# Down products of the last stage taken inner block by inner block, with PSUM banks that go round from group to group

### What is the reference?

```python
cls_tokens = x[:, :NCLS]           # NCLS = 6
patch_tokens = x[:, NCLS:]
patch_out = _gelu(patch_tokens @ moe0_W1 + moe0_b1) @ moe0_W2 + moe0_b2     # 192 -> 768 -> 192
...
h = h + _L1_ffn_ref(_layernorm(h, axis=-1), ...)
```

### What does the change do?

The down products take the inner blocks as the outer loop, in the order in which the GELUs produce them: for each pair k, wait for its two GELUs, then for both blocks of the pair four matmuls, one for each tile. The outputs of all four tiles are so finished only by the last pair, and TensorE signals them once, by 2. The three pairs of banks (2 and 3, 4 and 5, 6 and 7) go round: in group g the up products of pair k lie in pair (g + k) mod 3, and the down products go to pair g mod 3, which is that of the group's first pair of up products. All five engine programs of the stage are written out group by group in place of the loops.

```diff
@@ sync, gpsimd, scalar, vector: loops written out
-                    with sp.Fori(0, NG) as g:
+                    for g in range(0, NG):
-                    with g.Fori(0, NG) as _g:
+                    for _g in range(0, NG):
-                    with act.Fori(0, NG - 1) as _g:
-                        gelus()
+                    for g in range(NG - 1):
+                        gelus(g)
                         group()
-                    with v.Fori(1, NG - 1) as g:
+                    for g in range(1, NG - 1):
                         norms(g + 1)
                         keep_class_tokens(g + 1)
                         outputs(g)
@@ gelus(g)
-                                act.activation(hT[:, W * m:W * m + W], ps[2 + (2 * k + i + 2) % MT][:], ACT.Gelu,
+                                act.activation(hT[:, W * m:W * m + W], ps[2 + 2 * ((g + k) % TRIO) + i][:], ACT.Gelu,
@@ outputs(g)
-                            own(v.tensor_tensor(o, ps[2 + j // 2][:, D * (j % 2):D * (j % 2) + D], self.r("moe0_b2"), ALU.add))
+                            own(v.tensor_tensor(o, ps[2 + 2 * (g % TRIO) + j // 2][:, D * (j % 2):D * (j % 2) + D], self.r("moe0_b2"), ALU.add))
@@ up(g)
-                            if not first and k == TRIO - 1:
+                            bank = 2 + 2 * ((g + k) % TRIO)
+                            if g and k == TRIO - 1:
                                 pe.wait_ge(S["y_in"], 2)
                                 pe.sem_inc(S["y_in"], -2)
@@ down
-                    def down():
-                        for j in range(GRP):
-                            for m in range(MT):
-                                last = pe.matmul(ps[2 + j // 2][:, D * (j % 2):D * (j % 2) + D], hT[:, W * m + P * j:W * m + P * j + P],
-                                                 self.w_down[:, D * m:D * m + D], start=(m == 0), stop=(m == MT - 1))
-                            if j % 2:
-                                last.then_inc(S["y_ps"], 1)
+                    def down(g):
+                        for k in range(TRIO):
+                            pe.wait_ge(S["h_in"], 2)
+                            pe.sem_inc(S["h_in"], -2)
+                            for i in range(2):
+                                m = TRIO * i + k
+                                for j in range(GRP):
+                                    last = pe.matmul(ps[2 + 2 * (g % TRIO) + j // 2][:, D * (j % 2):D * (j % 2) + D],
+                                                     hT[:, W * m + P * j:W * m + P * j + P], self.w_down[:, D * m:D * m + D],
+                                                     start=(k + i == 0 and j % 2 == 0), stop=(k + i == TRIO), skip_group_check=True)
+                        last.then_inc(S["y_ps"], GRP // 2)
@@ order of the groups
-                        pe.wait_ge(S["h_in"], MT)
-                        pe.sem_inc(S["h_in"], -MT)
-                        down()
-                        if more:
+                        down(g)
+                        if g + 1 < NG:
                             turned()
-                            up()
+                            up(g + 1)
```

More of the change, by code:

```diff
@@ L2005, in group, with gelus @@
                         last.then_inc(S["zT_in"], 1)
-                    def gelus():
+                    def gelus(g):
                         for k in range(TRIO):
@@ L2012, in gelus @@
                                 m = TRIO * i + k
-                                act.activation(hT[:, W * m:W * m + W], ps[2 + (2 * k + i + 2) % MT][:], ACT.Gelu,
+                                act.activation(hT[:, W * m:W * m + W], ps[2 + 2 * ((g + k) % TRIO) + i][:], ACT.Gelu,
                                                bias=self.w_up[:, F + HF + m:F + HF + m + 1]).then_inc(S["h_in"], 1)
                     group()
-                    with act.Fori(0, NG - 1) as _g:
-                        gelus()
+                    for g in range(NG - 1):
+                        gelus(g)
                         group()
-                    gelus()
+                    gelus(NG - 1)
                     act.wait_ge(S["gates_m"], 1)
@@ L2142, in turn, with up @@
                         last.then_inc(S["zT_ps"], 1)
-                    def up(first=False):
+                    def up(g):
                         for k in range(TRIO):
-                            if not first and k == TRIO - 1:
+                            bank = 2 + 2 * ((g + k) % TRIO)
+                            if g and k == TRIO - 1:
                                 pe.wait_ge(S["y_in"], 2)
@@ L2150, in up @@
                                 m = TRIO * i + k
-                                pe.matmul(ps[2 + (2 * k + i + 2) % MT][:], self.w_up[:, P * m:P * m + P], zT[:, W * i:W * i + W],
+                                pe.matmul(ps[bank + i][:], self.w_up[:, P * m:P * m + P], zT[:, W * i:W * i + W],
                                           start=True, stop=False)
@@ L2154, in up @@
                                 rows = slice(64 * (1 - i), 64 * (1 - i) + 64)
-                                last = pe.matmul(ps[2 + (2 * k + i + 2) % MT][:], self.w_up[rows, F + P * k:F + P * k + P],
+                                last = pe.matmul(ps[bank + i][:], self.w_up[rows, F + P * k:F + P * k + P],
                                                  zT[rows, W * (1 - i):W * (2 - i)], start=False, stop=True)
@@ L2163, in turned @@
                         pe.sem_inc(S["zT_free"], 1)
-                    def down():
-                        for j in range(GRP):
-                            for m in range(MT):
-                                last = pe.matmul(ps[2 + j // 2][:, D * (j % 2):D * (j % 2) + D], hT[:, W * m + P * j:W * m + P * j + P],
-                                                 self.w_down[:, D * m:D * m + D], start=(m == 0), stop=(m == MT - 1))
-                            if j % 2:
-                                last.then_inc(S["y_ps"], 1)
+                    def down(g):
[9 more added lines that the diff above has]
+                        last.then_inc(S["y_ps"], GRP // 2)
                     turn()
                     turned()
-                    up(first=True)
-                    def step(more=True):
-                        if more:
+                    up(0)
+                    for g in range(NG):
+                        if g + 1 < NG:
                             pe.wait_ge(S["zc_ready"], 1)
@@ L2181, in step @@
                             turn()
-                        pe.wait_ge(S["h_in"], MT)
-                        pe.sem_inc(S["h_in"], -MT)
-                        down()
-                        if more:
+                        down(g)
+                        if g + 1 < NG:
                             turned()
-                            up()
-                    with pe.Fori(0, NG - 1) as _g:
-                        step()
-                    step(more=False)
+                            up(g + 1)
                     pe.wait_ge(T["cls_loaded"], 48)
```

### What does the profiler show before the change?

One profiled execution on the slowest core, in us unless ns is written; L12 is line 12 of the kernel. 1 busy time (PEld: TensorE's weight loads), 2 busy tenths in 40 slices (PEclk: granted clock), 3 DMA queues, 4 the chain that ended last, 5 costly groups with the idle time before them and its releaser, 6 DMA issues. The chain is left out here.

```text
span 3423.2 us, 99102 instructions
## 1 busy us (share of the span) xinstructions
PE 3200.1 (93%) x35492; PEld 2506.7 (73%) x35493; DVE 1987.2 (58%) x6033; ACT 1536.0 (45%) x4954; POOL 1135.3 (33%) x1503
## 2 busy tenths in 40 slices
PE   3999999999999999958899999689999999988998
PEld 2888888888888888747788888556666666645667
DVE  2666666666666666545544444337777777753332
ACT  1444444444444444412333333236777777752222
POOL 1223333333333333256600000037666666630000
PEclk9999999999999999979999999769999999989999
DMA  6000000000000000056511111110000000001000
GB/s 131 8 11 18 18 18 18 18 18 18 17 17 18 18 18 18 13 112 37 47 41 40 41 40 41 35 70 22 17 18 18 18 18 18 18 3 17 22 19 20
DMA packets 88238, 96.65 MB, mean 28 GB/s; under 512 B 25294, under 2 KB 80352, under 8 KB 87391
## 3 DMA queue, kind: packets, MB, share of 16 engines
q0 software_dynamic: 21600, 36.28, 6.6%
q1 hardware_dynamic: 66272, 55.42, 5.9%
HBM read 56.97 MB, written 33.82 MB: 27 GB/s over the span
## 5 line engine op out<-in xcount | busy, mean ns | idle before, releaser
L1204 ACT ACTIVATE hT<-bank,wb 128x128 f32<-128x128 f32 x816 | 225.8, 375 | 461.5 <-ACTq L1200 461.5
L1633 DVE TENSOR_REDUCE nm<-bank 128x3 f32<-128x384 f32 x512 | 261.5, 553 | 138.1 <-PE bank L1772 138.1
L1454 POOL DMA_INDIRECT yrow<-yslots,yrows x128 | 140.5, 1098 | 539.4 <-POOLq L1339 498.7
L1314 PE MATMUL bank<-shared,hT 128*128 x1632 | 301.5, 335 | 1.6 <-issue 1.0
L106 POOL TENSOR_TENSOR ln_ve<-ln_mv,consts 128x1 f32<-128x1 f32 x192 | 36.1, 188 | 775.0 <-POOLq L105 775.0
L1314 PEld LDWEIGHTS bank<-shared,hT 128*128 128x128 f32 x1632 | 261.5, 190 | 18.8 <-issue 3.7
L485 ACT ACTIVATE shared<-bank,nmax 128x128 f32<-128x128 f32 x768 | 269.5, 398 | 3.1 <-ACTq L482 2.5
L1510 ACT ACTIVATE ex<-bank 128x384 f32<-128x384 f32 x512 | 224.0, 495 | 77.9 <-PE bank L1784 77.9
L1772 PE MATMUL bank<-ke,qp 32*128 32x384 f32 x1024 | 241.6, 547 | 8.7 <-DVE nm L1633 1.3
L1784 PE MATMUL bank<-shared,kp 32*128 32x384 f32 x1024 | 239.2, 542 | 0.8 <-ACT ex L1510 0.8
L1297 PE MATMUL bank<-zT,wb 128*128 128x128 f32 x1632 | 214.2, 282 | 9.4 <-PEq L1291 6.1
(11 more groups left out here) (332 smaller groups left out, 7471.9 us busy)
## 6 DMA issues: line engine op xcount, KB each, us to landing
zt<-zslots SPq DMA_DIRECT2D x136, 96.0 KB, 1.9
yslots<-yt SPq DMA_DIRECT2D x136, 96.0 KB, 1.6
out<-ob SPq DMA_DIRECT2D x16, 366.0 KB
shared<-in_moe_w SPq DMA_DIRECT2D x1, 4608.0 KB, 15.4
moe_w<-in_a SPq DMA_DIRECT2D x1, 2910.0 KB
shared<-in_a SPq DMA_DIRECT2D x1, 2880.0 KB
moe_w<-in_moe_w SPq DMA_DIRECT2D x2, 1152.0 KB
zslots<-zrow,slot_ids POOLq DMA_INDIRECT x128, 2.4
```

The costliest lines, as they stand in the source:

```text
L1204: last = act.activation(hT[p][:, P * m:P * m + P], ps[2 * p + i][:, P * k:P * k + P], ACT.Gelu_apprx_tanh, bias=wb[p][:, F + HF + m:F + HF ...
L1314: last = pe.matmul(ps[4 + p][:, 0:D], hT[p][:, P * m:P * m + P], w2[:, bass.ds(e * (MT * D) + m * D, D)], start=(m == 0), stop=(m == MT - 1))
L1633: v.tensor_reduce(out=nm[x % 2][:, at:at + 3], in_=ps[i][:, 0:N3].rearrange("p (n j) -> p n j", j=P), op=ALU.max, axis=AX, negate=True).th ...
```

### What were the times without the change?

| | before |
|---|---|
| median of 3 runs (range) | 3424.23 us (3423.35 to 3427.08) |
| profiled execution: its own time | 3424.99 us |
| profiled execution: span | 3423.2 us |
| busy over the span: TensorE, VectorE, ScalarE, GpSimd | 3200.1, 1987.2, 1536.0, 1135.3 us |
| last stage: first to last work | 3080 to 3423 us of the span |
| 3120 to 3370 us: TensorE, VectorE, ScalarE busy | 242.74, 83.97, 63.96 of 250 us |
| 3120 to 3370 us: granted TensorE clock | 1.00 |

### What did the forecast say?

The prediction took TensorE to bound the last stage and summed 3424.2 - 9.3 + 1.5 + 0.9 = 3417.3 us, stated as 3417.6 since small waits tend to add. The range was 3412.5 to 3424.5 us.

### Faster or slower?

Change in run time: -0.3%.

| | before | after |
|---|---|---|
| median (range) of nine runs each | 3424.23 us (3420.13 to 3427.08) | 3413.91 us (3409.31 to 3416.03) |
| profiled execution: span | 3423.2 us | 3414.0 us |
| last stage, from TensorE's first turn to the last DMA issue | 333.98 us | 325.81 us |
| granted TensorE clock, mean | 0.971 | 0.972 |

The ratio is 0.997, 95% interval 0.9961 to 0.9979: the kernel became 7.2 to 13.4 us faster. In the profiled executions 8.17 us of the 9.2 us lie in the last stage. The rest lies ahead of it, where the two kernels have the same code.

The account below looks back on a forecast made before the run.

Parts of the forecast that it names:

- The waits removed: Last stage, ahead of the down products: TensorE's waits for the last GELU go, 9.3 us gained in all.
- The late turn: Last stage, TensorE's turn: VectorE's later norms make it wait some 0.11 us in fourteen groups, 1.5 us lost.
- The tail: End of the last stage: class gates follow the outputs 2.0 us later, ScalarE's slack is 1.1, 0.9 us lost.
- The way to the other side: VectorE, last stage: writing out doesn't shorten its chain; turn 1.0 us late in fourteen groups, about 3430 us.

### Why was the prediction right in its mechanism, and off in its sizes?

The main cause of the gain is that the down products no longer wait for the last pair of GELUs. With that wait alone put back into the changed kernel it took 3425.05 us, as slow as before (ratio 0.9997, 0.9987 to 1.0006). With the loops written out alone, in the kernel before, it took 3424.12 us (ratio 1.0005). The rotation of the banks is what makes the early start possible, since the down products no longer write into the pair of banks that the last GELU reads; that follows from the program and was not run by itself. The rotation and the order of the matmuls bring nothing as long as the wait stays: they are in the run with the wait put back.

The Trainium skill, "Perfetto Trace Analysis", section "Matmuls", says that independent groups of matmuls should go round through different PSUM banks so that reading one overlaps the next group's matmuls. The trace agrees: the down products start at 3136.28 us while ScalarE reads another pair of banks until 3136.51.

The prediction was 3417.6 us, the measured median 3413.91, inside the stated range. It gave "within 0.2%" a slightly higher chance (0.49) than "faster by over 0.2%" (0.42), and the kernel became 0.30% faster. Point by point, between the same places of the two traces:

- *The waits removed, forecast at 9.3 us, gave 12.9 us.* This is the term that was mis-sized most. The 0.52 us of idle time shown before the down products were taken as their price. The changed kernel was also run with the outputs of the first two tiles signalled two matmuls, about 0.65 us, before the end of the down products; nothing held TensorE up then. By starts, a group fell from 18.30 us before the change to 17.55 in that run, 0.75 us for 0.52 of shown idle time. Of the 0.23 us more, 0.16 lie between the start of the turn and that of the down products, which overlaps the turn's last matmuls when it need not wait (0.93 us between starts, where the turn alone is shown busy for 1.09), and 0.07 in the down products. The last group, whose down products have no turn before them, fell from 18.30 to 16.62 us, 1.68 for 1.54 shown. So the 284.15 us from the second turn to the gates became 271.26.
- *The late turn, forecast at 1.5 us, cost 4.6 us.* The mechanism was right: VectorE gets its outputs late, and the turn waits for its norms. The lengths of its parts were right within hundredths (adds 3.62 for 3.63 us, gap 0.33 for 0.3, norms 4.63 for 4.64), but the chain starts 0.43 us behind the end of the down products where 0.2 was put in. The turn came 9.15 us after that end, not 8.92, where TensorE is free after 8.82. By starts of the down products that is 17.85 us a group where 17.55 are possible, 0.30 in each of fourteen groups, 4.2 in all; the other 0.4 come from two groups that took 17.98 and 18.20 us, in which VectorE's adds took 3.74 and 3.97. The forecast called the 0.2 an estimate. The last group before the change shows a like figure: the second half of its outputs starts 0.22 us after the gates do, with only one wait before it. The first half has the wait for the store as well, and in the last group after the change it started 0.33 us after the gates; that this wait makes the 0.1 us was not tested. Where one counts from matters as well: the up products of a middle group start 7.80 us after the down products, the gates of the last 7.99, so that from the start of the down products VectorE needed 8.23 us in a middle group and 8.32 in the last. With the first half of the outputs signalled 0.65 us earlier the wait was gone, and the 275.87 us from the second turn to the gates became 271.26.
- *The tail, forecast at 0.9 us, cost 0.23 us.* VectorE did reach the class gates about 2.1 us later. The forecast took 1.1 us of that off as slack of ScalarE; it was 1.9. Idle time of 1.01 us before ScalarE's table load left the first class GELUs 1.12 us late, and the second ones, which had 1.39 us of idle time before them, were not late at all. By the program the third up products of the class tokens wait for those first GELUs, and what they reach was late by the 0.23.
- *The way to the other side* was that the written-out loop would not shorten VectorE's chain, with 3430 us. It did shorten it: adds and gap took 3.62 and 0.33 us, against 4.05 and 0.74 in the loop before. The changed kernel with VectorE in a loop of four rounds of three groups took 3419.37 us, still faster than before (ratio 0.9987, 0.9978 to 0.9997); the turn came 0.5 to 1.0 us late in its rounds. That is a milder case than the forecast's, as its adds took 4.0 us or more in only five of twelve groups and the long gap came only at the end of a round: 4.4 us a group on average for the two together, where the loop before took 4.8. An estimate for the loop before, from its 4.05 and 0.74: 0.84 us more in each of fourteen groups than written out, 11.8 us in all, more than the 8.3 gained from the second turn to the gates. The other side would then have been right in its sign; this was not run.

The sum by the traces: -12.9 + 4.6 + 0.2 = -8.1 us, and 0.1 more at the start of the stage, where the granted clock was 0.50 for about the first 7 us: 8.17 us, against a forecast of 6.9 and a measured 7.2 to 13.4. The 12.9 and the 4.6 are read from one profiled execution of the run with the earlier signal; its median, 3413.61 us in six runs, does not show the 4.6 as time. The two largest errors, 3.6 us too little gained and 3.1 too little lost, nearly cancelled; the nearness of the sum says little for its terms.

The Trainium skill, "Perfetto Trace Analysis", section "Tensor Engine Instruction (MATMUL, LD_WEIGHTS)", says that the profile's end of a matmul is estimated from the instruction's size and a delay of the memory, and not observed. The trace fits that: the up products start at 3126.23 us, while the down products before them, shown from 3118.43 on for 7.97 us, would end at 3126.40.

### What carries over to other kernels?

Price a wait of TensorE by the distance between starts with and without it, not by the idle time that the profile shows before it: here 0.52 us of idle time was worth 0.75. When a change makes results come later in a bunch, follow the engine that takes them to what it must do next for the bottleneck; here a program that had 0.85 us to spare became the next limit, and the written-out form of that program, worthless before, was then worth 5.4 us. And two waits of one engine that end one after the other within the same stretch do not add: with the late turn in place, putting the wait for the GELUs back cost 0.45 us a group (17.85 to 18.30) and not 0.75.

### What did the runs show of the hardware?

- In the written-out program VectorE's add of the residual starts 0.14 us after the end of the bias add (adds of a group 3.62 us, then 0.33 to the norms). In the one-group loop of the kernel before, 0.25 us stood there in every group (4.05 to 4.06 us, then mostly 0.74). In the loop with rounds of three groups the loss changed its place: the first group took 4.07 or 4.08, the third 3.62 and then 0.91 to 0.97 at the end of the round. By the program all three groups have the loop's register in the address, so the address alone does not explain the 0.25 us; its cause was not tested.
- In all four kernels with VectorE written out, the same residual add (third tile, group 12) had 0.50 us before it where others have 0.14, and the bias add of the second tile in group 9 came 0.11 us late. In the changed kernel the next groups took 18.20 and 17.98 us for it; with the wait put back the wait for the last GELU hid it, and with the loops alone VectorE's slack did. With VectorE in the loop of three the 0.50 was not there. So it goes with the place in the program and not with the data; its cause was not tested.
- Identical code ahead of the last stage took 3080.3 to 3092.1 us in six profiled executions, more than the whole gain of this change, so a difference of 5 us in one stage was read from the trace.
